# Causal-mask products of the first attention layer on 64x64 quarters of TensorE's array instead of 64x128 halves

## The diff under test

Each of the two mask products of a 128x128 diagonal block still contracts over 64 rows of the same half of the array. It now takes only the 64 columns of the identity that are not zero (`ident_h[rows, a, at]`) and writes only the 64 output rows that these columns reach (`at`), so the tile is 64 rows by 64 columns, and the two products of a block write different output rows. The number of products, of weight loads and of streamed mask columns (128 each) stays as it was, as do the order of issue, the waits and the second layer.

```diff
                 to = parts[part][4]
-                rows = slice(P // 2 * h, P // 2 * (h + 1))
-                left, right = (ident_h[rows, a], mask_h[rows, a]) if lay.tiles == 2 else (ident_b, mask_b)
-                mm = nc.tensor.matmul(ps_s[:, bank_s + j, to:to + P], left, right, start=False, stop=a == lay.tiles - 1)
+                rows, at = slice(P // 2 * h, P // 2 * (h + 1)), slice(P // 2 * a, P // 2 * (a + 1))
+                if lay.tiles == 2:
+                    mm = nc.tensor.matmul(ps_s[at, bank_s + j, to:to + P], ident_h[rows, a, at], mask_h[rows, a],
+                                          start=False, stop=True)
+                else:
+                    mm = nc.tensor.matmul(ps_s[:, bank_s + j, to:to + P], ident_b, mask_b, start=False, stop=True)
...
                 h = map_of(g, s, e) // 2
-                rows = slice(P // 2 * h, P // 2 * (h + 1))
-                left, right = (ident_h[rows, a], future_h[rows, a]) if lay.tiles == 2 else (ident_b, future_b)
-                mm = nc.tensor.matmul(ps_t[:, n % BANKS, to:to + P], left, right, start=False, stop=a == lay.tiles - 1)
+                rows, at = slice(P // 2 * h, P // 2 * (h + 1)), slice(P // 2 * a, P // 2 * (a + 1))
+                if lay.tiles == 2:
+                    mm = nc.tensor.matmul(ps_t[at, n % BANKS, to:to + P], ident_h[rows, a, at], future_h[rows, a],
+                                          start=False, stop=True)
+                else:
+                    mm = nc.tensor.matmul(ps_t[:, n % BANKS, to:to + P], ident_b, future_b, start=False, stop=True)
```

## The computation

```python
x = L0_attn_hidden_states                      # (2, 1024, 512)
xn = _layernorm(x)
x = x + attn(xn, ...) + ffn(xn, ...)

# attn: two maps for each of 32 heads, 16 features
causal = jnp.where(jnp.tril(jnp.ones((S, S), dtype=bool)), 0.0, -1e+30)
s1 = jnp.einsum('bhqd,bhkd->bhqk', q1, k1) * scale + causal
s2 = jnp.einsum('bhqd,bhkd->bhqk', q2, k2) * scale + causal
a1, a2 = softmax(s1), softmax(s2)
attn = jnp.einsum('bhqk,bhkd->bhqd', a1 - lam_full * a2, v) * (1.0 - LAMBDA_INIT)
```

## Where the time went without the edit

| what | value |
|---|---|
| time, median of 3 runs | 2363.57 us (2359.61 to 2364.66) |
| profiled execution: time, span | 2362.7 us, 2360.9 us |
| TensorE, matmuls | 2170.0 us busy, 92% of the span, 16776 instructions |
| TensorE, weight loads | 1449.5 us, 61% |
| VectorE | 1497.4 us, 63% |
| ScalarE | 1048.4 us, 44% |
| attention, first layer | about 345 to 1440 us of the span |
| stretch 700 to 1050 us: TensorE, VectorE, ScalarE busy | 338.22, 272.12, 238.03 us of 350 |
| granted TensorE clock in that stretch | 1.00 |
| weight loads of L1048: idle just before them | 254.9 us, of it 173.1 us until ScalarE's exponentials (L1152) |
| ScalarE's exponentials (L1152): idle just before them | 465.6 us, of it 345.4 us until the masks of L1061 |

### One profiled run, no edit

One profiled execution on the slowest core, in us unless ns is written; L12 is line 12 of the kernel. 1 busy time (PEld: TensorE's weight loads), 2 busy tenths in 40 slices (PEclk: granted clock), 3 DMA queues, 4 the chain that ended last, 5 costly groups with the idle time before them and its releaser, 6 DMA issues. The chain is left out here.

```text
span 2360.9 us, 42742 instructions
## 1 busy us (share of the span) xinstructions
PE 2170.0 (92%) x16776; PEld 1449.5 (61%) x16776; DVE 1497.4 (63%) x1933; ACT 1048.4 (44%) x1900; POOL 255.2 (11%) x217
## 2 busy tenths in 40 slices
PE   3798796999999999999999999999976999999999
PEld 3677674655555555555555555555565888888887
DVE  4877874677777777777777766666235444334443
ACT  3343341266666666666666665556611111111010
POOL 1533531000000000000000000000000111111111
PEclk9898897599999999999999999999987999999999
DMA  5344436333333333332223454350082000000001
GB/s 181 143 158 163 151 152 171 42 47 47 47 47 47 47 45 47 45 44 44 44 42 45 81 112 96 84 115 9 11 341 65 27 28 20 7 27 27 27 1 71
DMA packets 96872, 173.81 MB, mean 74 GB/s; under 512 B 31706, under 2 KB 44634, under 8 KB 95722
## 3 DMA queue, kind: packets, MB, share of 16 engines
q1 hardware_dynamic: 96708, 171.50, 29.9%
HBM read 108.47 MB, written 61.15 MB: 72 GB/s over the span
## 5 line engine op out<-in xcount | busy, mean ns | idle before, releaser
L1152 ACT ACTIVATE att_probs<-att_scores_t 128x512 f32<-128x512 f32 x1440 | 786.2, 601 | 465.6 <-PE att_scores_t L1061 345.4
L998 PE MATMUL att_scores<-att_k_stack,att_q_stack 48*128 48x512 f32 (+5 forms) x1920 | 705.2, 420 | 44.2 <-DVE att_neg_tops L1193 19.8
L1048 PE MATMUL att_scores_t<-att_q_stack,att_k_stack 50*128 50x512 f32 (+5 forms) x1920 | 719.2, 423 | 10.3 <-ACT att_probs L1152 10.2
L1190 DVE TENSOR_REDUCE att_neg_tops<-att_scores 128x2 f32<-128x1024 f32 x480 | 564.7, 1220 | 103.8 <-PE att_scores L998 59.3
L1048 PEld LDWEIGHTS att_scores_t<-att_q_stack,att_k_stack 50*128 50x128 f32 (+1 forms) x1920 | 349.2, 188 | 254.9 <-ACT att_probs L1152 173.1
L1193 DVE TENSOR_REDUCE att_neg_tops<-att_scores 128x8 f32<-128x1024 f32 x240 | 293.9, 1224 | 195.1 <-PE att_scores L1011 189.3
L998 PEld LDWEIGHTS att_scores<-att_k_stack,att_q_stack 48*128 48x128 f32 (+1 forms) x1920 | 354.3, 192 | 101.7 <-DVE att_neg_tops L1190 41.2
L1099 PE MATMUL att_out<-att_probs,att_v_stack 128*32 128x512 f32 (+3 forms) x3840 | 385.5, 497 | 0.0
L1658 PE MATMUL ps_gate_up<-ht_all,win 128*128 128x512 f32 x1536 | 365.3, 390 | 16.0 <-DVE win L1734 16.0
L1011 PE MATMUL att_scores<-att_masks 64*128 64x128 bf16 (+1 forms) x2304 | 352.9, 226 | 0.0
L1061 PE MATMUL att_scores_t<-att_masks 64*128 64x128 bf16 (+1 forms) x2304 | 347.0, 225 | 0.0
(11 more groups left out here) (131 smaller groups left out, 1756.8 us busy)
## 6 DMA issues: line engine op xcount, KB each, us to landing
q_parts<-q_parts SPq DMA_DIRECT2D x48, 512.0 KB, 2.7
att_q_stack<-q_parts SPq DMA_DIRECT2D x192, 128.0 KB
k_parts<-q_parts SPq DMA_DIRECT2D x24, 512.0 KB, 3.0
att_k_stack<-k_parts SPq DMA_DIRECT2D x192, 64.0 KB
att_q_stack<-q_parts SPq DMA_DIRECT2D x24, 512.0 KB
att_k_stack<-k_parts SPq DMA_DIRECT2D x24, 512.0 KB
h_parts<-ht SPq DMA_DIRECT2D x16, 512.0 KB, 3.3
ht_all<-h_parts SPq DMA_DIRECT2D x2, 4096.0 KB, 24.1
```

Of the source, the lines that this page charges most:

```text
L998: mm = nc.tensor.matmul(ps_s[:, bank_s + j, to:to + width], q, k, start=True, stop=diagonal is None)
L1048: mm = nc.tensor.matmul(ps_t[:, n % BANKS, to:to + width], k, q, start=True, stop=diagonal is None)
L1152: nc.scalar.activation(probs[:, (NS * g + s) % PROBS, map_of(g, s, e)], ps_t[:, n % BANKS], ACT.Exp, scale=layer_of(g).scale).then_inc(exp ...
L1190: nc.vector.tensor_reduce(tops[:, par, maps, to], ps_s[:, bank:bank + 2], AX.X, ALU.max, negate=True).then_inc(freed, 1)
```

## Expected

TensorE was taken to set the pace in the masked steps. Two shape changes of 0.11 us less 0.06 us gained give +0.16 us a round, about +165 us over 1024 rounds: likeliest 2530 us, range 2330 to 2650 us.

## On the chip

The edit cost 14.7% of the run time.

The changed kernel takes 2710.9 us (median of 4 executions, 2705.03 to 2714.76) against 2364.11 us: ratio 1.1468, 95% interval 1.144 to 1.1496. It is 347 us slower. A ratio and its interval go by those executions of a kernel that lie within 1.5% of its fastest.

The account below looks back on a forecast made before the run.

Parts of the forecast that it names:

- That the kernel gets slower, and through the change of tile shape: First-layer rounds: changing tile shape twice, 64x128 to 64x64 and back, costs more than parallel masks gain; slower, chance 0.73.
- The strongest way to the other side: Masked rounds: only a change of row tiling costs; 61 us come back, some lost to waits, about 2320 us; faster, chance 0.22.
- The gain of at most 0.06 us a round: First-layer masks: two masks of a half run at once on different column quarters, at most 61 us in all.
- The size of a change: Each round's shape changes: next product starts after 0.14 us instead of 0.03 us, so 0.11 us lost at each.
- That little is absorbed: Masked steps: little of about +165 us is absorbed, as the other engines already idle behind the masks.
- The direct term: First-layer rounds: two shape changes less the 0.06 us gain, +0.16 us a round, about +165 us over 1024 rounds.
- the two halves, which can no longer drift apart: Array halves in the first layer: no longer drifting apart may add some more time; no size given.
- the sum: First-layer rounds: two changes at 0.11 us and 0.06 us back give +0.16 us each, about +165 us over 1024.

## Afterwards

### Why the prediction was wrong

The main cause: the mask products left the 64x128 tile shape of the score products around them, and each round of the first layer (two score products and the four mask products behind them, 32 rounds in a group of four maps) changed shape twice. Of the 32 groups, 29 run at a steady pace and hold 318 of the 352 us by which the span grew. In them the changes of shape took 133 us directly, and the gaps they left in TensorE's stream let the granted clock fall from 1.00 to a mean of 0.79, which took another 185 us. The two parts come from a straight line through the lengths of the 29 groups against their time at half the clock: 34.9 us for a group at the full clock, 30.3 us before, and 0.37 us more for each microsecond at half the clock. 2530 us were predicted, 2330 to 2650 us as the range; 2710.9 us were measured.

- **That the kernel gets slower, and through the change of tile shape: right.** With one mask product on the full 128x128 array in place of two on 64x64 quarters, so with a change of shape but no 64x64 tile, the kernel was also slower, by a ratio of 1.1066, and a round with 256 score columns took 0.53 us at the full clock against 0.31 us before. The 64x64 product is not slow in itself: with each one issued four times, a round took 0.19 us more at the full clock, 0.06 us for each further one. With the masks of two maps issued together, so half the changes, the quarters cost 1.1 us a group at the full clock instead of 4.6 us. The Trainium skill, TensorEngine Tiling (Array Packing), Key Properties, states that a change of tiling mode drains the array; the traces agree, for a change of columns (64x128 to 64x64) and for one of rows alone (64x128 to 128x128).
- **The strongest way to the other side, that a change within the 64-row halves costs nothing (2320 us): it did not happen.** The change from 64x128 to 64x64 keeps the row tiling, and the round still grew by 0.19 to 0.20 us.
- **The gain of at most 0.06 us a round, from quarters that run at once: right.** The four masks of a round now start within 0.01 us, where the second of a half started 0.06 us after the first. The gain is contained in the next figure.
- **The size of a change, 0.11 us each and 0.16 us net a round: nearly right, a little low.** At the full clock a round grew from 0.35 to 0.55 us with 384 score columns and from 0.31 to 0.50 us with 256. The estimate came from the one change of shape that the kernel already made, 0.14 us from the last mask to the probability products, and that reading was sound.
- **That little is absorbed: nearly right.** 32 rounds of 0.19 to 0.20 us would be 6.2 us a group; at the full clock a group grew by 4.6 us, so a quarter of it was absorbed (TensorE's idle time, as the trace shows it, fell from 1.0 to 0.3 us a group). The direct term, forecast as 165 us for 32 groups, comes to 4.6 x 32 = 147 us. Whether the two halves, which can no longer drift apart, added anything was not measured by itself.
- **The step that failed: the sum took the full clock for granted.** The prediction never spoke of the granted clock; it priced a gap as the time of the gap alone. In the changed kernel a group spends on average 17.4 us of its 41.3 at a clock of 0.50, and each of these microseconds costs 0.37 us, 6.4 us a group. Over the 29 groups that is 185 us, more than the whole term that was forecast, and without it the time would have been 2364 + 147 = 2511 us, inside the range.
- **That gaps lower the clock was tested from both sides.** With the old 64x128 products and one wait of TensorE added in each round, the clock of the 29 steady groups fell to 0.75 and the kernel took 2808.05 us. With the quarters issued twice the clock was 0.82, and issued four times over it came back to 0.98, with as many changes of shape. In the executions profiled the 29 groups then took 1230.93 us, against 1246.41 us with twice: more work in less time. The kernel as a whole took 2781.79 us, against 2764.36 us with twice. The Trainium skill, TensorE: Matmul & The Clock Gate, What's actually happening, says that the clock follows how busy the array has recently been and has two states; the stretches at 0.50 and 1.00 agree.
- **The trace of the kernel before had a hint.** Its only stretch of the attention with a clock well below 1.00 is the start, 395.62 to 487.62 us at 0.63. The clock first fell to 0.50 in a wait of 13.95 us for a DMA. It then stayed there while the score and mask products of the first groups ran with hardly a probability product between them, from 445 us on with TensorE shown as busy all of the time, and came back at about 464 us:

```profile
445.00:463.00 18.00, 18.00 (x139) 14.35 (x138) 10.44 (x9) 8.35 (x15) 0.00 (x0) 0.50 0.00 1
```

  Why it is low there was not tested, but the row says that this layer's short products do not bring the full clock in every order.

Where in a group the clock falls can be read from the trace of the changed kernel: in 25 of 30 times it fell within 3.5 us of a group's start, and in the other five 13 us behind it. What stays open: why it falls there, how wide or how frequent the gaps must be, and why with each quarter issued twice the clock returned in some groups (37.27 us at 1.00) and not in others (47.4 us at 0.72).

### What to carry to other kernels

A small product wedged between others should keep their tile shape: smaller tiles that run more in parallel gained 0.06 us a round here, and the two changes of shape lost 0.25 us. If another shape is needed, gather its products; issuing the masks of two maps together cut the direct cost from 4.6 to 1.1 us a group, though the new order itself cost 40 us in the kernel. And price a gap in TensorE's stream twice, once as time and once for the clock: where the clock reads 1.00 and the stream is already broken into short products, gaps of a tenth of a microsecond, repeated in each round, can cost as much again through the clock, and here cost more (185 against 133 us).

### What the runs showed of the hardware that was not expected

- The clock can be bought back with useless work: with each mask product issued four times the granted clock of the steady groups was 0.98, issued once 0.79. As a whole it did not pay: 2781.79 us against 2710.9 us.
- Some 0.1 us of gap at each change of shape, with the engine shown as 99% busy (1189.52 of 1197.42 us), were enough for stretches of up to 27.5 us at half the clock. The busy share does not show them; the distances of the starts do.
- A weight load of a 64x64 quarter is no shorter than one of a 64x128 half. The line of the transposed masks in the changed kernel (duration in ns: least, median, most), and below it the same line in the kernel before, where the second layer's loads are counted in:

```profile
L1064 PEld LDWEIGHTS att_scores_t<-att_masks x2048: 102/103/125, 454.8 to 1773.5; 64*64 64x64 bf16 x187
```

```profile
L1061 PEld LDWEIGHTS att_scores_t<-att_masks x2304: 92/96/147, 446.5 to 1701.7; 64*128 64x128 bf16 x171, 128*128 128x128 bf16 x21
```

  The Trainium skill, TensorEngine Tiling (Array Packing), Restrictions, says that column tiling turns the fast weight load off; 103 ns for 64 columns against 96 ns for 128 agrees with that.
- The same kernel can draw different clocks: with one mask product on the full array, five executions lay between 2612.14 and 2703.89 us, and the span followed the clock.
